# A decoder layer with sixteen experts: fp32 second layers of four experts become two-part f16, with a changed lead-in and redrawn places

## Chip, cores and metric

The kernel runs on one core of one Trainium2 chip. The time is device microseconds (us) of one execution; lower is better. The core has five engines that run their own instruction lists in order and meet through semaphores: TensorE (PE), ScalarE (ACT), VectorE (DVE), GpSimd (POOL) and SyncE (SP, which only issues DMAs). PEld is PE's weight load.

## What is computed

32 sequences of 128 tokens with 128 channels go through one layer: linear attention, cross attention to 77 context rows, and a mixture of 16 experts. Each part is added to its input and normalised. Cut to what matters here:

```python
q = gelu(x @ Wq.T + bq) + 0.21;  k = gelu(x @ Wk.T + bk) + 0.21;  v = x @ Wv.T + bv
out = rope(q) @ (rope(k).T @ v) / (q . mean(k))        # per head, 16 heads of 8
x = layernorm(x + layernorm(out + x) * gamma + beta)
x = layernorm(x + softmax((x@Wq)(ctx@Wk).T / sqrt(8)) @ (ctx@Wv) @ Wo + bo)
c = weights of the 4 best of 16 experts (softmax, renormalised), 0 for the others
for e in range(16):                                     # every expert on every token
    acc += (gelu(x @ w1[e] + b1[e]) @ w2[e] + b2[e]) * c[:, e]     # w1 128x256, w2 256x128
x = layernorm(x + acc)
```

## The kernel before

The sequences go in 8 groups of 4, so a group has 512 tokens. Three stages are in flight: while the experts of group f run, cross attention of group f+1 and linear attention of group f+2 are woven in. body(f, g, a) writes that out for each engine: 16 experts with four places each, 64 places. The dictionaries PE_AT, ACT_AT, DVE_AT and POOL_AT say at which place an engine issues each step; PE_ZERO, ACT_ZERO and so on hold for group 0. A place sets only the order on its own engine. Two bodies ahead of group 0 (FIRST, then EARLY with ONE) are the lead-in: linear attention of group 0, then cross attention of group 0 with linear attention of group 1. There PE runs idle matmuls, counted by PE_FILL0 and PE_FILL1, ahead of some steps. Groups 1 to 5 are alike (steady); group 6 has no linear attention left, group 7 only experts.

Per expert e: first (PE, L1001 to L1003) computes x2 @ w1 in three f16 products of high and low parts into the one pair of banks bH; gelu (L716, ACT) writes g32, a ring of four, and must be done before first of e+1 can write bH again; second (PE) runs three experts later (LAG) into the one bank bY; combine (L1372, DVE) multiplies by the token's weight and adds, and must be done before second of the next expert. For 12 experts (SPLIT, all but 0, 4, 8, 12) the middle layer is cut into two f16 parts: high copies g32 to gh (L705 on ACT, L1361 on DVE for experts 2, 6, 10, 14), low subtracts it from g32 into gl (L540, POOL), and second is three f16 products (L1022 to L1024). gh and gl are rings of three over the split experts. Experts 0, 4, 8 and 12 (WHOLE) skip that: second reads g32 and fp32 weights (L1026); the trace shows 16 instructions for its 8 matmuls.

Cross attention on ACT: four exponentials (L679), for which the activation table is loaded and later loaded back for gelu; on PE scores (L924), scores_t (L939), values (L962). Linear attention on PE: q (L788), kv01 and kv23 (L800, bank bE, behind the eviction of q and of v), k_mean (L810), kv (L817), den (L823), out (L830). The weights come in the lead-in: w1 in one DMA (L594), w2 in eight (L611), issued by ACT at its places W1_W and LOAD_W; each of seven quarters is cut into parts by two ACT passes (L600, L602, places HIGH_W) and a subtraction on POOL (L531, LOW_W), and the fp32 quarter of w2 is scaled by one more ACT pass (L605).

Of the kernel before, what the change touches and what calls it, by code (L numbers as in the profile page):

```python
# [90 lines left out]
DVE_AT = dict(high=3, q=23, kv01=17, kv23=22, k_rot=26, k_mean=26, kv=31, den=33, out=33, norm1=37, norm2=41,  # L91
              x1=49, v1=47, k=57, q_x=63, scores=(5, 8, 9, 11, 15, 16, 20, 20), max=22, pairs=(42, 47), wo=55,
              x2=59, x2_t=61, logits=0, weights=3, cw=11, b2=61, combine=0, finish=51, q_sin=31, sums=31, xl=1,
              cw_hl=42)
POOL_AT = dict(x_beta=31, k_rot=22, q_rot=23, res=34, norm1=39, norm2=41, x1=21, x2=57, finish=27, low=2)

PE_FIRST = dict(x_t=0, q=14, kv01=21, cx_t=26, kv23=40, v1=46, k=52, k_mean=51, kv=52, den=56, out=58, x1_t=58,
                q_x=63)
PE_EARLY = dict(scores=(0, 0, 4, 5, 5, 5, 5, 5), max_t=7, scores_t=(9, 14, 21, 30), values=(17, 30, 32, 36),
                u_t=(39, 47), ao_t=51, wo=54, x2_t=63)  # L100
PE_ONE = dict(x_t=0, q=0, kv01=0, kv23=1, k_mean=6, kv=12, den=18, out=23, cx_t=35, v1=51, k=53, x1_t=63,
              q_x=63)
PE_ZERO = dict(x_t=0, q=1, kv01=6, kv23=9, k_mean=26, kv=29, den=30, out=31, cx_t=39, v1=44, x1_t=51, k=56,
               q_x=63, scores=(4, 5, 6, 8, 13, 13, 19, 20), max_t=23, scores_t=(27, 29, 34, 36), values=(33, 35,
               38, 39), wo=50, x2_t=63, logits=0, c_t=48, b2=52, first=2, next=0, second=2, u_t=(40, 45),
               ao_t=47)
ACT_FIRST = dict(x_t=0, q=15, cx_t=24, kv23=22, k=32, x1_t=63, q_x=63)
ACT_EARLY = dict(max_t=12, scores_t=(16, 16, 20, 39), u=(32, 40), ao_t=46, x2_t=63)
ACT_ONE = dict(x_t=0, q=0, kv23=8, cx_t=43, k=53, x1_t=55, q_x=62)
ACT_ZERO = dict(x_t=0, q=0, kv23=15, cx_t=41, x1_t=55, k=57, q_x=63, max_t=25, scores_t=(27, 29, 35, 37),  # L110
                x2_t=63, weights=1, c_t=51, gelu=3, high=3, u=(37, 41), ao_t=47)
DVE_FIRST = dict(q=4, kv01=0, kv23=5, v1=31, k_rot=8, k_mean=33, q_sin=11, k=53, kv=41, den=43, out=44,
                 norm1=57, norm2=57, x1=60, q_x=61, xl=0)
# [1381 lines left out]
```

## Time and profile before

| | |
|---|---|
| median of 3 runs | 617.83 us (616.39 to 619.74) |
| span of the profiled execution | 616.8 us (no other time is listed for it) |
| busy: PE, DVE, ACT, POOL | 94%, 72%, 66%, 51% |
| lead-in, to the first layer of expert 0 of group 0 | 91.15 us |
| group 0; groups 1 to 5; group 6 | 69.85; 66.4 to 66.6; 64.54 us |
| from there to the end (group 7 and tail) | 58.9 us |

The first line of the page gives busy time and its share of the span. In the windows, each stretch has its length, then each engine's busy time and number of instructions, then the clock that was granted to PE (1.00 is 2.4 GHz, 0.50 is 1.2). In the timeline a row has start, length, engine, line, operation, what it writes and reads, and how many follow each other; in brackets the idle time ahead of it and what ended it. Lengths of matmuls contain the way through the array; distances of starts say what they cost in a row.

### The profile page before, as it was taken

To read this page: it belongs to the slowest core of one execution; us is meant where nothing else is said; L and a number is where in the kernel's file an instruction comes from. 1 tells how busy PE (TensorE), PEld (TensorE's weight loads), DVE (VectorE), ACT (ScalarE), POOL (GpSimd) and SP (SyncE) were. 2 spreads that over 40 slices of the span, in tenths; PEclk is the share of its full clock that TensorE was granted. 3 is DMA by queue.
4 is the path that set the end of the run, shared out by engine and by line. 5 is a ranking of instruction groups with operands and counts; after the bars stand their busy time and mean duration, and the time that the engine had idled before them with its cause. 6 is when DMAs were issued, how large, how long until landed. Compare 5 with 4: busy or idle time off the path is not lost. (4 is left out here: it accounts for less than half of the span.)

```text
span 616.8 us, 17220 instructions
## 1 busy us (share of the span) xinstructions
PE 578.8 (94%) x6780; PEld 414.5 (67%) x6780; DVE 445.3 (72%) x1504; ACT 405.0 (66%) x520; POOL 314.0 (51%) x199
## 2 busy tenths in 40 slices
PE   6798888999999999999999999999999988899994
PEld 2544644777677877777677767786677756585664
DVE  2467476758897888888887889788878886267456
ACT  1425754796659765886579666976588657866661
POOL 5165432646357444665357544834566536155553
PEclk9898997999999999999999999999999999899999
DMA  6540111010200030002100120003000110000000
GB/s 179 157 138 27 46 49 43 5 30 1 72 14 10 2 91 28 22 2 62 56 21 3 46 73 19 4 2 108 10 22 3 35 55 4 2 19 2 2 18 18
DMA packets 31607, 23.08 MB, mean 37 GB/s; under 512 B 2808, under 2 KB 30216, under 8 KB 31528
## 3 DMA queue, kind: packets, MB, share of 16 engines
q1 hardware_dynamic: 23801, 16.59, 9.2%
q10 hardware_dynamic: 7375, 4.97, 2.7%
q8 instruction: 54, 0.88, 0.6%
q0 software_dynamic: 352, 0.43, 0.4%
q14 instruction: 25, 0.20, 0.1%
HBM read 13.90 MB, written 5.46 MB: 31 GB/s over the span
## 5 line engine op out<-in xcount | busy, mean ns | idle before, releaser
L540 POOL TENSOR_TENSOR gl<-g,gh 128x1024 f16<-128x1024 f32 x96 | 204.1, 2135 | 176.3 <-ACT gh L705 104.3
L716 ACT ACTIVATE g<-ps,b 128x512 f32<-128x512 f32 x256 | 168.5, 686 | 91.8 <-PE ps L1003 90.4
L1372 DVE SCALAR_TENSOR_TENSOR acc<-ps,cw,acc 128x128 f32<-128x128 f32 x448 | 125.9, 344 | 67.6 <-PE ps L1024 50.9
L1022 PE MATMUL ps<-w2h,gh 128*128 128x128 f16 x768 | 133.6, 219 | 1.9 <-DVE acc L1372 1.5
L1024 PE MATMUL ps<-w2h,gl 128*128 128x128 f16 x768 | 133.4, 219 | 0.0
L1023 PE MATMUL ps<-w2l,gh 128*128 128x128 f16 x768 | 133.4, 219 | 0.0
L1001 PE MATMUL ps<-x2h,w1h 128*128 128x512 f16 x256 | 98.6, 385 | 4.8 <-ACT g L716 4.8
L1003 PE MATMUL ps<-x2h,w1l 128*128 128x512 f16 x256 | 98.0, 383 | 0.0
L1002 PE MATMUL ps<-x2l,w1h 128*128 128x512 f16 x256 | 98.0, 383 | 0.0
L1022 PEld LDWEIGHTS ps<-w2h,gh 128*128 128x128 f16 x768 | 75.1, 98 | 18.1 <-issue 10.8
L1023 PEld LDWEIGHTS ps<-w2l,gh 128*128 128x128 f16 x768 | 75.1, 98 | 5.4 <-issue 1.6
L1024 PEld LDWEIGHTS ps<-w2h,gl 128*128 128x128 f16 x768 | 75.1, 98 | 0.0
L705 ACT CAST gh<-g 128x1024 f16<-128x1024 f32 x64 | 66.9, 1045 | 1.1
L1026 PE MATMUL ps<-w,g 128*128 128x128 f32 x512 | 64.1, 278 | 0.0
L1026 PEld LDWEIGHTS ps<-w,g 128*128 128x128 f32 x512 | 60.2, 192 | 5.2 <-issue 3.7
L679 ACT ACTIVATE w_stage<-ps 77x2048 f32<-77x2048 f32 x32 | 60.0, 1874 | 4.3 <-PE ps L939 4.1
L1245 DVE TENSOR_REDUCE mx<-ps 128x8 f32<-128x616 f32 x64 | 48.6, 793 | 14.1 <-PE ps L924 14.0
L488 POOL TENSOR_TENSOR rstd<-ve,half_pow 128x4 f32<-128x4 f32 x31 | 31.8, 1025 | 46.4 <-DVE ve L1118 44.8
L1001 PEld LDWEIGHTS ps<-x2h,w1h 128*128 128x128 f16 x256 | 25.0, 98 | 32.2 <-ACT g L716 14.7
L1003 PEld LDWEIGHTS ps<-x2h,w1l 128*128 128x128 f16 x256 | 25.3, 99 | 30.9 <-issue 1.1
L762 PE MATMUL ps<-idle 128*128 128x512 f16 x143 | 37.0, 403 | 0.0
L1002 PEld LDWEIGHTS ps<-x2l,w1h 128*128 128x128 f16 x256 | 25.2, 99 | 14.4 <-issue 0.6
(189 smaller groups left out, 900.2 us busy)
## 6 DMA issues: line engine op xcount, KB each, us to landing
q_rep<-q_parts SPq DMA_DIRECT2D x24, 128.0 KB
x<-in_x SPq DMA_DIRECT2D x8, 256.0 KB, 3.6
w_stage<-in_L_ffn_w ACTq DMA_DIRECT2D x1, 2048.0 KB, 10.9
q_swap<-q SPq DMA_DIRECT2D x16, 128.0 KB, 2.1
q_parts<-qx SPq DMA_DIRECT2D x16, 128.0 KB, 2.1
...
```

What stands on the lines that cost most here:

```text
L540: pool.tensor_tensor(gl[:, j % SPLIT_RING, :, :], g32[:, e % RING, :, :], gh[:, j % SPLIT_RING, :, :], ALU.subtract).then_inc(s["lo"], 1)
L679: act.activation(prob[:, b % 2, :].rearrange("p (r n) -> p r n", r=4), ps[0:CTX, 0:4, :], ACT.Exp, scale=float(HD) ** -0.5).then_inc(s["pr ...
L705: act.copy(gh[:, j % SPLIT_RING, :, :], g32[:, e % RING, :, :]).then_inc(s["hi"], 1)
L716: act.activation(g32[:, e % RING, h, :], bH[:, h, :], ACT.Gelu, bias=b1[:, e, h:h + 1], scale=1.0 / WS).then_inc(s["gelu"], 1)
L1001: pe.matmul(bH[:, h, :], wh, x2h[:, :], start=True, stop=False)
L1002: pe.matmul(bH[:, h, :], wh, x2l[:, :], start=False, stop=False)
L1003: pe.matmul(bH[:, h, :], wl, x2h[:, :], start=False, stop=True).then_inc(s["h_p"], 1)
L1022: pe.matmul(o, ghb, w2h[:, j, h, :], start=(h == 0), stop=False)
L1023: pe.matmul(o, ghb, w2l[:, j, h, :], start=False, stop=False)
L1024: m = pe.matmul(o, glb, w2h[:, j, h, :], start=False, stop=(h == HALF - 1))
L1026: m = pe.matmul(o, g32[:, e % RING, h, tok], w2[:, j, h, :], start=(h == 0), stop=(h == HALF - 1))
L1372: m = dve.scalar_tensor_tensor(out=(acc_all if e == E - 1 else acc)[:, b, :], in0=second_bank(f, e)[:, b * P:(b + 1) * P], scalar=cw[:, b, ...
```

## The change

All 16 experts are split; WHOLE, the fp32 w2 and its scaling pass are gone. gh and gl become rings of three over all experts. DVE takes the copies of experts 2, 5, 8, 11, 14, ACT those of the other eleven. gelu waits for the subtraction four experts back instead of the second layer. w2 is loaded in four quarters, staged in the four slots of g32, and cut like w1; so there are eight high and eight low parts instead of seven. kv01 and kv23 of group 0 go to banks bY and bH[1], those of group 1 to bE and bH[1]; a step that has its own bank doesn't wait for the eviction of q or v. A gelu on one element stands on ACT right behind its first DMA issues. The places of all engines are redrawn, the loads later; PE_FILL0 and PE_FILL1 stay.

```diff
-SPLIT = tuple(e for e in range(E) if e % 4)
-WHOLE = tuple(range(0, E, 4))
-BY_VECTOR = tuple(range(2, E, 4))
-BY_SCALAR = tuple(e for e in SPLIT if e not in BY_VECTOR)
+BY_VECTOR = (2, 5, 8, 11, 14)
+BY_SCALAR = tuple(e for e in range(E) if e not in BY_VECTOR)
...
-PE_AT = dict(x_t=3, q=7, kv01=8, kv23=22, k_mean=28, kv=32, den=35, out=36, cx_t=43, v1=46, x1_t=54, k=54,
-             q_x=63, scores=(8, 8, 10, 12, 13, 14, 20, 20), max_t=26, scores_t=(29, 35, 39, 40), values=(39, 40,
-             42, 42), wo=55, x2_t=62, logits=0, c_t=57, b2=62, first=3, next=0, second=0, u_t=(43, 45), ao_t=49)
+PE_AT = dict(x_t=2, q=7, kv01=8, kv23=21, k_mean=26, kv=30, den=31, out=36, cx_t=43, v1=51, x1_t=53, k=56,
+             q_x=63, scores=(8, 8, 9, 10, 13, 14, 20, 20), max_t=25, scores_t=(29, 34, 39, 40), values=(38, 40,
+             42, 42), wo=53, x2_t=62, logits=1, c_t=59, b2=60, first=3, next=0, second=0, u_t=(42, 45), ao_t=51)
-ACT_AT = dict(x_t=3, q=5, kv23=25, cx_t=42, x1_t=54, k=55, q_x=63, max_t=27, scores_t=(32, 38, 39, 40), x2_t=62,
-              weights=0, c_t=61, gelu=1, high=3, u=(40, 45), ao_t=52)
+ACT_AT = dict(x_t=0, q=6, kv23=25, cx_t=46, x1_t=55, k=57, q_x=63, max_t=25, scores_t=(31, 38, 39, 40), x2_t=61,
+              weights=2, c_t=59, gelu=1, high=3, u=(40, 42), ao_t=54)
...
-HIGH_W = (44, 56, 67, 68, 68, 76, 122)
-LOW_W = (76, 78, 80, 80, 92, 96, 124)
-SCALE_W = (119,)
-LOAD_W = (8, 29, 45, 57)
-W1_W = (6,)
-ROWS_W = (17, 59)
+HIGH_W = (49, 66, 67, 68, 70, 72, 73, 99)
+LOW_W = (68, 77, 79, 89, 93, 113, 114, 117)
+LOAD_W = (43, 44, 55, 57)
+W1_W = (32,)
+ROWS_W = (37, 40)
...
+        def keys_bank(a, j):
+            if isinstance(a, int) and a < 2:
+                return ((bY, bE)[a], bH[:, 1, :])[j]
+            return bE
...
+            act.wait_ge(s["i_ones"], 2)
+            act.activation(half_pow[0:1, B:B + 1], half_pow[0:1, 0:1], ACT.Gelu).then_inc(s["i_set"], 1)
...
             def high(f, e):
                 since(act, "gelu", HALF * (E * f + e + 1))
-                if j >= SPLIT_RING:
-                    since(act, "y_p", E * f + SPLIT[j - SPLIT_RING] + 1)
-                else:
-                    since(act, "y_p", E * (f - 1) + SPLIT[j - SPLIT_RING] + 1)
-                act.copy(gh[:, j % SPLIT_RING, :, :], g32[:, e % RING, :, :]).then_inc(s["hi"], 1)
+                since(act, "y_p", E * f + e - SPLIT_RING + 1)
+                act.copy(gh[:, (E * f + e) % SPLIT_RING, :, :], g32[:, e % RING, :, :]).then_inc(s["hi"], 1)
...
-                        since(act, "y_p", n - RING + 1)
+                        since(act, "lo", n - RING + 1)
...
-                        if j == 0:
-                            since(pe, "qg", a + 1)
-                        else:
-                            since(pe, "v", 2 * a + 1)
+                        if keys_bank(a, j) is bE:
+                            if j == 0:
+                                since(pe, "qg", a + 1)
+                            else:
+                                since(pe, "v", 2 * a + 1)
...
             def second(f, e):
-                        if e in SPLIT:
-                            ghb, glb = gh[:, j % SPLIT_RING, h, tok], gl[:, j % SPLIT_RING, h, tok]
-                            pe.matmul(o, ghb, w2h[:, j, h, :], start=(h == 0), stop=False)
-                            pe.matmul(o, ghb, w2l[:, j, h, :], start=False, stop=False)
-                            m = pe.matmul(o, glb, w2h[:, j, h, :], start=False, stop=(h == HALF - 1))
-                        else:
-                            m = pe.matmul(o, g32[:, e % RING, h, tok], w2[:, j, h, :], start=(h == 0), stop=(h == HALF - 1))
+                        ghb, glb = gh[:, slot, h, tok], gl[:, slot, h, tok]
+                        pe.matmul(o, ghb, w2h[:, e, h, :], start=(h == 0), stop=False)
+                        pe.matmul(o, ghb, w2l[:, e, h, :], start=False, stop=False)
+                        m = pe.matmul(o, glb, w2h[:, e, h, :], start=False, stop=(h == HALF - 1))
```

## Rows read from the trace of the kernel before

**Rows 1.** The page: busy us, share, instructions; granted clock in 40 slices.

```profile
PE 578.8 (94%) x6780; PEld 414.5 (67%) x6780; DVE 445.3 (72%) x1504; ACT 405.0 (66%) x520; POOL 314.0 (51%) x199
...
PEclk9898997999999999999999999999999999899999
```

**Rows 2.** Windows: the lead-in, a steady group, group 6.

```profile
0.00:91.15 91.15, 75.37 (x613) 43.88 (x614) 48.11 (x140) 41.46 (x52) 42.02 (x45) 0.94 0.35 101
...
294.04:360.47 66.43, 65.69 (x830) 49.36 (x828) 54.98 (x187) 48.10 (x62) 36.24 (x22) 1.00 0.12 33
...
493.34:557.88 64.54, 58.80 (x763) 42.06 (x759) 39.68 (x138) 45.03 (x55) 28.40 (x16) 0.97 0.07 19
```

**Rows 3.** Groups by line over the span: count, busy us, mean ns of one.

```profile
L540 POOL TENSOR_TENSOR gl<-g,gh 128x1024 f16<-128x1024 f32 x96 | 204.1, 2135 | 176.3 <-ACT gh L705 104.3 <-DVE gh L1361 71.9
L716 ACT ACTIVATE g<-ps,b 128x512 f32<-128x512 f32 x256 | 168.5, 686 | 91.8 <-PE ps L1003 90.4
...
L705 ACT CAST gh<-g 128x1024 f16<-128x1024 f32 x64 | 66.9, 1045 | 1.1
...
L1361 DVE CAST gh<-g 128x1024 f16<-128x1024 f32 x32 | 22.3, 696 | 0.0
```

**Rows 4.** Timeline of PE in a steady group: a split block, and expert 7's stretch.

```profile
308.40 0.22 PE L1022 MATMUL ps<-w2h,gh 128*128 128x128 f16 x1
...
309.74 0.38 PE L1001 MATMUL ps<-x2h,w1h 128*128 128x512 f16 x1
...
316.48 0.39 PE L1001 MATMUL ps<-x2h,w1h 128*128 128x512 f16 x1
...
317.78 0.95 PE L810 MATMUL ps<-mean_col,kg 128*128 128x1 f32 x8
318.59 2.03 PE L1026 MATMUL ps<-w,g 128*128 128x128 f32 x16
320.56 0.42 PE L939 MATMUL ps<-q_rep,k_rep 32*77 32x128 f16 x16
```

**Rows 5.** Timeline of PE in group 7: one slot with an fp32 block.

```profile
577.43 0.38 PE L1001 MATMUL ps<-x2h,w1h 128*128 128x512 f16 x1
...
578.90 2.02 PE L1026 MATMUL ps<-w,g 128*128 128x128 f32 x16
580.76 0.38 PE L1001 MATMUL ps<-x2h,w1h 128*128 128x512 f16 x1
```

**Rows 6.** Windows: from expert 7's first layer to expert 11's, steady group and group 6.

```profile
316.48:338.50 22.02, 21.47 (x347) 16.91 (x345) 17.12 (x60) 20.25 (x20) 13.90 (x9) 1.00 0.05 16
515.62:538.51 22.89, 19.37 (x311) 13.47 (x309) 7.96 (x34) 20.24 (x20) 7.36 (x4) 0.93 0.01 3
```

**Rows 7.** Timeline of ACT in the steady group: expert 7's gelu and its copy.

```profile
317.34 1.33 ACT L716 ACTIVATE g<-ps,b 128x512 f32<-128x512 f32 x2 [0.18 <-PE ps L1003]
318.70 1.05 ACT L705 CAST gh<-g 128x1024 f16<-128x1024 f32 x1
```

**Rows 8.** Timelines of DVE and POOL: a small write alone and beside a subtraction.

```profile
34.66 0.17 DVE L1118 TENSOR_SCALAR ve<-mv 128x4 f32<-128x4 f32 x1
...
332.14 2.13 POOL L540 TENSOR_TENSOR gl<-g,gh 128x1024 f16<-128x1024 f32 x1 [0.57 <-ACT gh L705]
...
332.99 1.31 DVE L1118 TENSOR_SCALAR ve<-mv 128x4 f32<-128x4 f32 x1
```

**Rows 9.** Timeline of ACT in the lead-in: issues of loads, first gelu.

```profile
9.84 5.90 ACTq L611 DMA_DIRECT2D w<-in_L_ffn_w  x2
...
17.12 0.69 ACT L631 ACTIVATE qg<-ps,bq 128x512 f32<-128x512 f32 x1
...
29.89 0.93 ACTq L611 DMA_DIRECT2D g<-in_L_ffn_w  x2
```

**Rows 10.** Timeline of PE in the lead-in: idle matmuls, then kv01.

```profile
11.56 2.75 PE L762 MATMUL ps<-idle 128*128 128x512 f16 x12
...
17.86 0.35 PE L800 MATMUL ps<-wkvh,xh 128*128 128x256 f16 x1 [3.55 <-ACT qg L631]
```

More of the change, by code:

```diff
@@ L91 @@
[L91 to L97, printed above, removed]
-                q_x=63)
@@ L99 @@
[L99 to L105, printed above, removed]
-               ao_t=47)
@@ L107 @@
[L107 to L113, printed above, removed]
@@ L114 @@
-DVE_EARLY = dict(scores=(0, 0, 0, 0, 0, 0, 0, 9), max=12, pairs=(26, 27), wo=55, x2=61, x2_t=63)
-DVE_ONE = dict(q=0, kv01=0, kv23=6, k_rot=14, k_mean=14, q_sin=16, kv=16, den=20, out=24, norm1=24, v1=34,
-               norm2=26, k=38, x1=35, q_x=62, xl=0)
-DVE_ZERO = dict(high=3, q=2, kv01=8, kv23=16, k_rot=25, k_mean=24, kv=27, den=29, out=29, norm1=31, norm2=38,
-                x1=46, v1=45, k=56, q_x=63, scores=(4, 5, 10, 11, 11, 16, 18, 18), max=20, pairs=(43, 44),
-                wo=53, x2=59, x2_t=62, logits=2, weights=3, cw=11, b2=58, combine=1, finish=45, q_sin=13,
-                sums=35, xl=0, cw_hl=23)
@@ new lines @@
+ACT_AT = dict(x_t=0, q=6, kv23=25, cx_t=46, x1_t=55, k=57, q_x=63, max_t=25, scores_t=(31, 38, 39, 40), x2_t=61,
+              weights=2, c_t=59, gelu=1, high=3, u=(40, 42), ao_t=54)
+DVE_AT = dict(high=3, q=17, kv01=14, kv23=21, k_rot=26, k_mean=25, kv=27, den=34, out=36, norm1=37, norm2=43,
+              x1=51, v1=51, k=57, q_x=63, scores=(5, 6, 9, 11, 14, 15, 20, 20), max=23, pairs=(43, 48), wo=56,
+              x2=59, x2_t=62, logits=0, weights=5, cw=10, b2=62, combine=0, finish=48, q_sin=32, sums=26, xl=1,
+              cw_hl=47)
@@ new lines @@
+POOL_AT = dict(x_beta=25, k_rot=21, q_rot=29, res=31, norm1=41, norm2=41, x1=10, x2=54, finish=31, low=3)
+PE_FIRST = dict(x_t=0, q=16, kv01=26, cx_t=40, kv23=35, v1=49, k=53, k_mean=43, kv=52, den=55, out=56, x1_t=60,
+                q_x=63)
+PE_EARLY = dict(scores=(1, 1, 1, 1, 1, 1, 3, 3), max_t=8, scores_t=(8, 13, 22, 32), values=(16, 26, 36, 38),
+                u_t=(37, 41), ao_t=44, wo=58, x2_t=61)
+PE_ONE = dict(x_t=0, q=0, kv01=0, kv23=0, k_mean=4, kv=13, den=13, out=14, cx_t=40, v1=42, k=46, x1_t=55,
+              q_x=61)
@@ new lines @@
+PE_ZERO = dict(x_t=0, q=1, kv01=7, kv23=9, k_mean=28, kv=28, den=30, out=31, cx_t=39, v1=43, x1_t=51, k=55,
+               q_x=63, scores=(4, 5, 5, 6, 8, 8, 19, 20), max_t=23, scores_t=(27, 28, 34, 36), values=(33, 35,
+               38, 39), wo=48, x2_t=63, logits=0, c_t=47, b2=50, first=2, next=0, second=2, u_t=(40, 43),
+               ao_t=47)
+ACT_FIRST = dict(x_t=6, q=16, cx_t=29, kv23=27, k=42, x1_t=51, q_x=63)
+ACT_EARLY = dict(max_t=7, scores_t=(11, 21, 22, 35), u=(35, 36), ao_t=46, x2_t=63)
@@ new lines @@
+ACT_ONE = dict(x_t=0, q=3, kv23=7, cx_t=37, k=41, x1_t=57, q_x=58)
+ACT_ZERO = dict(x_t=0, q=1, kv23=19, cx_t=39, x1_t=57, k=56, q_x=63, max_t=24, scores_t=(26, 27, 35, 37),
+                x2_t=63, weights=1, c_t=50, gelu=2, high=3, u=(37, 39), ao_t=48)
+DVE_FIRST = dict(q=11, kv01=1, kv23=13, v1=30, k_rot=21, k_mean=15, q_sin=26, k=40, kv=31, den=35, out=50,
+                 norm1=50, norm2=54, x1=58, q_x=59, xl=0)
+DVE_EARLY = dict(scores=(0, 0, 2, 3, 4, 4, 9, 10), max=13, pairs=(28, 33), wo=43, x2=45, x2_t=63)
@@ new lines @@
+DVE_ONE = dict(q=5, kv01=0, kv23=0, k_rot=18, k_mean=15, q_sin=18, kv=18, den=20, out=23, norm1=24, v1=38,
+               norm2=24, k=42, x1=40, q_x=50, xl=0)
+DVE_ZERO = dict(high=3, q=6, kv01=8, kv23=15, k_rot=25, k_mean=26, kv=27, den=27, out=30, norm1=31, norm2=40,
+                x1=47, v1=47, k=54, q_x=63, scores=(6, 7, 10, 11, 11, 16, 16, 18), max=19, pairs=(40, 42),
+                wo=53, x2=59, x2_t=63, logits=3, weights=3, cw=8, b2=56, combine=1, finish=50, q_sin=12,
+                sums=39, xl=0, cw_hl=23)
@@ L533, in low @@
             def low(f, e):
-                j = SPLIT.index(e)
                 if e in BY_VECTOR:
@@ L547, in body @@
                         at = main
-                        if f is not None and p % PLACES == at["low"] and e in SPLIT:
+                        if f is not None and p % PLACES == at["low"]:
                             low(f, e)
@@ L1006, in second @@
                 n = E * f + e
[L1007 to L1014 removed]
+                slot = n % SPLIT_RING
+                since(pe, "lo", n + 1)
                 if second_bank(f, e) is bY:
```

59 lines of the change are left out of this document (21 added, 38 removed).

## The prediction

> **What bounds the kernel now.** I read the page's busy shares first: TensorE (PE) is busy 94% of the span, its clock at full speed in nearly every slice [rows 1]. Read alone, that says: what comes off PE comes off the time. The windows of single groups qualify it [rows 2]. A steady group (groups 1 to 5, one row stands for five that agree to 0.2 us) takes 66.43 us with PE busy 65.69. Group 6 has no linear attention left to do, so PE is busy only 58.80, that is 6.9 us less, yet it takes 64.54: 1.9 less. So something else is nearly as long. The windows of one stretch show what. I call it the zone: from the first layer of expert 7 to that of expert 11. There ScalarE (ACT) runs the four softmax exponentials, with four table loads, between the gelus. In a steady group the zone is 22.02 us with ACT busy 20.25; in group 6 it has 2.1 us less of PE work, ACT is busy 20.24, and it takes no less, 22.89 at a granted clock of 0.93 [rows 6]. The rest of a steady group, 66.43 - 22.02 = 44.41 us, is PE's: its blocks there follow each other with hardly a gap. So a group is an ACT stretch of 22 and a PE stretch of 44. The lead-in ahead of the first expert is 91.15 us, a serial chain in which PE is kept warm by idle matmuls. The profiled span, 616.8, lies 1.0 below the median of the runs, 617.8; no other time is listed for that execution. I sum against the span and add 1.0.
>
> **1. Second layers of experts 0, 4, 8, 12.** Removed: per group four blocks of 16 fp32 instructions. One runs from 318.59 to 320.56, 1.97 us [rows 4], one in the last group from 578.90 to 580.76, 1.86 [rows 5]; what follows it makes the difference. Added: four blocks of 24 f16 matmuls, 308.40 to 309.74, 1.34 us [rows 4]. Gain 0.52 to 0.63 a block, I take 0.54 over all: 32 x 0.54 = 17.3 us of PE work. What it is worth depends on where the block lies. Expert 4's lies in the zone (the very block at 318.59), where ACT sets the end: nothing. Experts 0, 8 and 12 lie in the PE stretch: 3 x 0.54 = 1.6. But the redrawn places also move PE's k_mean from behind expert 7's first layer (28) to ahead of it (26), out of the zone into the PE stretch: 318.59 - 317.78 = 0.81 us [rows 4]. Left: 0.8 a group. I allow 0.25 for new waits (kv and den now stand next to each other, 30 and 31, so that den waits for VectorE's mask of kv; their group of gaps lies in the zone, with ACT as cover, but only just) and take 0.55 for each of groups 1 to 5: 2.8. Bounds per group: 2.2 (all four count, if the zone shortens too) and -1.0 (see the third rival).
>
> **2. ACT.** Splitting 16 experts instead of 12, with five instead of four on VectorE, adds three f16 copies of 1.045 us per group to ACT (8 to 11) [rows 3]. ACT has 66.43 - 48.10 = 18.3 us idle in a steady group [rows 2], but only 1.8 of it in the zone [rows 6]. The added copies lie outside it (experts 0, 4, 6, 10 and 12 come to ACT, 5 and 11 leave it; 10's stands at the zone's end, behind gelu 10). Inside, the list is as before: copies of experts 7 and 9, four exponentials, four table loads, gelus 7 to 10. One thing is new there: a copy now waits until the second layer three experts back is done (ring of three over all experts; before, three split experts back was four experts back). For expert 7 the gelu began at 317.34 and the copy at 318.70, right behind it [rows 7]; now it waits for expert 4's second layer, which with 1.34 ends about 316.48 + 1.30 + 1.34 = 319.1, plus 0.2: 0.6 us later, and the table load, the exponential and gelu 8 stand behind it on ACT. In exchange PE reaches expert 9's first layer sooner behind gelu 8 (it was PE that was late there), about 0.7. So the zone stays at 22.0, between 21.3 and 23.
>
> **3. GpSimd and VectorE.** Four more subtractions of 2.135 us a group on GpSimd (POOL) [rows 3]: 36.2 + 8.5 = 44.8 of 66 us, still not the bound; between its release and its use lie three first and two second layers, 3 x 1.30 + 2 x 1.34 = 6.6 [rows 4], for a copy and a subtraction of 3.2. VectorE (DVE) gets one more copy of 0.696 [rows 3], on 55.0 of 66.4 [rows 2]. But the two get in each other's way. A DVE write of 128x4 that takes 0.17 us alone [rows 8] took 1.31 when it came while POOL subtracted (332.14 to 334.27), and ended with it [rows 8]. The Trainium skill, Advanced Engine Details and Errata, section VectorE Performance Modes, has a rule that speaks against this change: two-port VectorE instructions and GpSimd instructions block each other, as they share the second SBUF port. By that rule the extra subtractions block extra DVE work; the third rival prices it from rows.
>
> **4. Last group.** No attention, each expert is first layer, second layer, combine. Four blocks at 1.86 - 1.34 = 0.52: 2.1 us [rows 4, 5]. ACT's 2 x 0.686 + 1.045 = 2.4 and POOL's 2.1 per expert [rows 3] stay under a slot without the fp32 block, 580.76 - 577.43 - 0.52 = 2.8 [rows 5].
>
> **5. Group 6 and group 0.** Group 6: three blocks outside the zone and no k_mean: 1.5. Group 0: same edits, but its second and third experts wait for the q_rep copies and lose clock, which the change leaves; I take 1.0, between -1 and 3.
>
> **6. Lead-in.** Before: ACT issues the w1 load early and then sits 5.90 us in the issue of two w2 loads, loads a table, and does the first gelu at 17.12 [rows 9]; the k and v matmuls wait for it, as they share its bank, and start at 17.86 [rows 10]. After: weight loads come later, the table is in place early, and kv01 and kv23 of groups 0 and 1 have own banks. Then kv01 stands only behind its 12 idle matmuls, which ended at 11.56 + 2.75 = 14.3 [rows 10]: 3.6 us sooner. The gelu can run soon after 11.6, where q's matmuls end, ahead of need. What is late next: VectorE's evictions, then the same chain. Against that: the last four w2 issues now stand on ACT between the copy of x1 and that of q, 2 x 0.93 [rows 9], part of it beside PE's q matmul: I take 0.8 lost. In the second lead-in pass two high parts instead of one stand ahead of the first exponential (two passes of 1.05, a copy like that of rows 3), but the mask of maxima comes earlier, and the w2 rescale with its last high part no longer stands near the end. Sum: 3.5 gained, between 1 (loads now collide with the k and q copies through DRAM) and 4.5.
>
> **Sum.** 616.8 - 3.5 - 1.0 - 2.8 - 1.5 - 2.1 = 605.9, plus 1.0: **607 us**. Own range of this case, from the bounds of lead-in, group 0 and steady waits: 600 to 612.
>
> **Rivals.**
> First, PE is the bound all through: then 17.3 + 3.5 = 20.8 come off, 597. For it: 94% busy; the places are redrawn, and work may move into the zone's gaps. Against: the two zones of rows 6.
> Second, the lead-in doesn't get shorter (a later wait, on the q_rep copies or the exponentials, takes its place): 607 + 3.5 = 610.5. For it: the idle matmuls, 19 ahead of group 1's q among them, are unchanged.
> Third, slower: low parts on POOL and two-port work on DVE block each other where a combine stands behind it. The second layers share one PSUM bank, so PE waits for the combine. Price: a DVE copy or moment that meets a running subtraction waits half to all of its length, 1.1 to 2.1 us. One such wait a group on the path, and a late copy on ACT (0.6), is 2.2 x 8 = 17.6: 607 + 17.6 = 624. It decides from 10.9 / 8 = 1.4 us a group. For it: 1.31 in rows 8, and POOL's share grows by a quarter. Against: DVE's idle time, 11 us a group, takes most of it now. By the rule of the Trainium skill named above it would be likelier than I make it; the trace shows such blocking, but not yet on PE.
> Fourth, the clock: with PE idle longer in the zone, the clock falls there in steady groups too, as in group 6: 22.89 - 22.02 = 0.9 [rows 6], up to twice that, in five groups: 612 to 616.
>
> **How the numbers follow.** Chances: forecast 0.50, first 0.16, second 0.12, third 0.12, fourth 0.10. The likeliest gives 607. The range of 8 in 10 takes in the first rival's 597 with its spread and the fourth's end: 595 to 618. This kernel's runs spread by 0.5%, so I call within 0.5% (614.7 to 620.9) the same. Faster: forecast, first, second and half of the fourth, 0.79; same 0.11; slower 0.10.
>
> **What would show it.** The zone at 22 us with ACT busy over 20: step 1 and 2 right; at 20 or less, the first rival. Steady period 65.9 (64.2 by the first, over 67 by the third). First layer of expert 0 at 87.6, kv01 at 14.3. Last group 2.81 per expert in every slot. DVE's 128x4 writes staying under 0.6 on average, POOL's subtractions at 2.1. Wrong if ACT's exponentials start closer together, or if the group's gaps move to PE waits on the low parts.

## The result, and the profile after

The changed kernel takes 669.1 us (median of 4 runs, 666.7 to 671.7), the kernel before 618.3 in the same set: ratio 1.085, interval 1.080 to 1.089. Forecast was 607, with 595 to 618 as range. The profiled execution has 668.8 us and a span of 667.0, 50.2 more than the span before. Further down, a time without an interval is that of one execution unless it is said otherwise; of before_new_steady two were taken, in a slower and a faster state (649.9 and 639.0 us), and its trace is that of the slower.

The page of the changed kernel, to be read beside [rows 1]: busy time and share of each engine, and the granted clock in 40 slices.

```profile
PE 586.0 (88%) x7036; PEld 411.4 (62%) x7036; DVE 512.1 (77%) x1512; ACT 426.0 (64%) x545; POOL 383.6 (58%) x232
...
PEclk9988689999899899999999999999889989898999
```

PE has 6 points of its share less. POOL has its 32 added subtractions; DVE grew almost without added work, by 66.8 us for eight more instructions. The windows say where: lead-in, group 1, a steady group at full clock (group 3), its zone, group 5, group 6, and group 7 with the tail, as in [rows 2, 6].

```profile
0.00:96.72 96.72, 81.11 (x614) 47.58 (x614) 49.76 (x143) 40.34 (x53) 42.71 (x45) 0.89 0.34 96
...
165.08:240.53 75.45, 67.94 (x862) 49.42 (x859) 64.47 (x188) 51.13 (x65) 45.15 (x26) 0.95 0.08 23
...
312.87:385.26 72.39, 64.87 (x861) 47.39 (x859) 64.88 (x188) 50.98 (x65) 44.99 (x26) 1.00 0.10 30
339.48:361.40 21.92, 20.39 (x346) 15.61 (x345) 17.90 (x52) 20.38 (x20) 18.35 (x11) 1.00 0.02 4
...
458.82:533.81 74.99, 67.29 (x857) 49.52 (x855) 65.18 (x189) 51.02 (x65) 43.69 (x26) 0.95 0.08 24
533.81:603.87 70.06, 60.65 (x794) 42.75 (x792) 46.72 (x140) 47.20 (x58) 38.46 (x20) 0.93 0.06 17
603.87:667.00 63.13, 49.55 (x542) 34.21 (x538) 40.19 (x136) 31.77 (x45) 36.57 (x20) 0.96 0.03 10
```

The zone is 21.92, as before. Group 3 is 72.39 for 66.43, all of it in the PE stretch (50.5 for 44.4), and DVE is busy 64.88 for 54.98 with one instruction more (0.70): 9.2 us of lengthening in one group. The balance against the span before: lead-in +5.6, group 0 -1.5, groups 1 to 5 together +36.4, group 6 +5.5, group 7 and tail +4.2; sum +50.2.

The five groups are not alike: 75.45, 72.34, 72.39, 73.56 and 74.99 us. Groups 2 and 3 have a granted clock of 1.00, groups 1, 4 and 5 of 0.95, 0.98 and 0.95, and these three are 6.9 us longer together than three like group 3. In group 1 PE waits 1.19 and 0.38 us for two maxima that stand on DVE behind a 128x4 write of 2.13 us; it is busy 2.47 of the 4.04 us from 172.36 on, and in the next 5.60 us the clock is 0.70, a mean of its two levels. Group 3 has the same two waits and keeps 1.00; why stays open.

Groups of DVE instructions by line and shape, changed kernel (count, busy, mean ns): fin, the last norm's output; resg, a step of the first norm; q_cos, a product for the rotation of q; ps, a sum of the router's softmax that is scaled. The same groups have 342, 341, 693 and 170 ns in the kernel before:

```profile
L1401 DVE TENSOR_SCALAR fin<-acc_all,mv,rstd 128x128 f32<-128x128 f32 x28 | 24.3, 928 | 0.0
L1176 DVE SCALAR_TENSOR_TENSOR resg<-res,mv,wide 128x128 f32<-128x128 f32 x32 | 20.8, 709 | 0.0
L1126 DVE TENSOR_TENSOR q_cos<-q,cst 128x512 f32<-128x512 f32 x8 | 14.6, 1824 | 0.3
L1315 DVE TENSOR_SCALAR ps<-ps_ 128x4 f32<-128x4 f32 x8 | 11.9, 1483 | 0.3
```

None of them was changed. The timelines of DVE, POOL and PE in group 3 show what happens to one (start, length; in brackets the wait ahead):

```profile
320.16 2.13 DVE L1315 TENSOR_SCALAR ps<-ps_ 128x4 f32<-128x4 f32 x1
...
330.19 1.11 DVE L1356 SCALAR_TENSOR_TENSOR acc<-ps,cw,acc 128x128 f32<-128x128 f32 x4
331.22 0.46 DVE L1123 TENSOR_SCALAR q<-qg 128x512 f32<-128x512 f32 x1
331.71 2.50 DVE L1126 TENSOR_TENSOR q_cos<-q,cst 128x512 f32<-128x512 f32 x1
334.14 1.49 DVE L1233 TENSOR_REDUCE mx<-ps 128x8 f32<-128x616 f32 x2
335.55 0.59 DVE L1356 SCALAR_TENSOR_TENSOR acc<-ps,cw,acc 128x128 f32<-128x128 f32 x2
```

```profile
320.13 2.13 POOL L542 TENSOR_TENSOR gl<-g,gh 128x1024 f16<-128x1024 f32 x1 [1.80 <-ACT gh L701]
...
327.17 6.50 POOL L542 TENSOR_TENSOR gl<-g,gh 128x1024 f16<-128x1024 f32 x3 [3.68 <-DVE gh L1345]
```

```profile
336.81 0.22 PE L1012 MATMUL ps<-w2h,gh 128*128 128x128 f16 x1 [1.78 <-DVE acc L1356]
```

The 128x4 write begins with a subtraction and ends with it (322.29 and 322.26). q_cos begins inside the third of three subtractions (end 333.67) and ends 0.54 behind it. Behind q_cos on DVE stand two maxima and the combine, and PE's next second layer waits 1.78 us for that combine, since they share a bank. The combine itself (330.19, read from PSUM) ran beside a subtraction in 1.11 for four, as it does without one. In the same group a cast, resg, fin, a 128x4 write of the moments, x2n and cw_hl are lengthened too: some ten instructions.

Over the whole span, the waits of PE ahead of the second layer, kernel before and changed kernel:

```profile
L1022 PE MATMUL ps<-w2h,gh 128*128 128x128 f16 x768 | 133.6, 219 | 1.9 <-DVE acc L1372 1.5
```

```profile
L1012 PE MATMUL ps<-w2h,gh 128*128 128x128 f16 x1024 | 185.1, 224 | 21.3 <-DVE acc L1356 19.6
```

The combine is not the only way to PE: its waits for the maxima went from 1.8 to 13.6 us, for x1 from 0.8 to 11.7, for kv from 0.4 to 6.0. For a low part of POOL it waits 0.2 us in all.

Theory: DVE instructions whose operands all lie in SBUF are held while a POOL subtraction runs. Rivals: A, the redrawn order costs the time by itself; B, ACT's copy waits for the second layer three back; C, POOL's own time to the low part.

### The profile page after: what moved, and what is told of

Read it like the earlier page. It is cut to its first block and busy times, and to the rows that moved or that the text cites. A ratio compares the mean times of both kernels' runs of the same rounds, so it can differ in the third digit from the quotient of the medians.

```text
span 667.0 us, 17829 instructions
## 1 busy us (share of the span) xinstructions
PE 586.0 (88%) x7036; PEld 411.4 (62%) x7036; DVE 512.1 (77%) x1512; ACT 426.0 (64%) x545; POOL 383.6 (58%) x232
## 5 line engine op out<-in xcount | busy, mean ns | idle before, releaser
L542 POOL TENSOR_TENSOR gl<-g,gh 128x1024 f16<-128x1024 f32 x128 | 274.4, 2154 | 117.5 <-DVE gh L1345 62.3
L1012 PE MATMUL ps<-w2h,gh 128*128 128x128 f16 x1024 | 185.1, 224 | 21.3 <-DVE acc L1356 19.6
L1013 PE MATMUL ps<-w2l,gh 128*128 128x128 f16 x1024 | 184.9, 224 | 0.0
L1014 PE MATMUL ps<-w2h,gl 128*128 128x128 f16 x1024 | 184.8, 223 | 0.0
L1356 DVE SCALAR_TENSOR_TENSOR acc<-ps,cw,acc 128x128 f32<-128x128 f32 x448 | 125.5, 341 | 63.4 <-PE ps L1014 63.1
L1012 PEld LDWEIGHTS ps<-w2h,gh 128*128 128x128 f16 x1024 | 102.7, 100 | 49.4 <-issue 39.2
L701 ACT CAST gh<-g 128x1024 f16<-128x1024 f32 x88 | 91.9, 1044 | 34.6 <-PE ps L1014 34.3
L1013 PEld LDWEIGHTS ps<-w2l,gh 128*128 128x128 f16 x1024 | 102.7, 100 | 7.3 <-issue 2.2
L1014 PEld LDWEIGHTS ps<-w2h,gl 128*128 128x128 f16 x1024 | 102.8, 100 | 0.0
L959 PE MATMUL ps<-w_stage,v_pad 77*32 77x128 f32 x1024 | 35.7, 287 | 2.7 <-DVE oz L1169 2.5
L1345 DVE CAST gh<-g 128x1024 f16<-128x1024 f32 x40 | 33.5, 837 | 2.0 <-ACT g L712 2.0
```

Source lines behind the costliest of these rows:

```text
L542: pool.tensor_tensor(gl[:, slot, :, :], g32[:, e % RING, :, :], gh[:, slot, :, :], ALU.subtract).then_inc(s["lo"], 1)
L701: act.copy(gh[:, (E * f + e) % SPLIT_RING, :, :], g32[:, e % RING, :, :]).then_inc(s["hi"], 1)
L1012: pe.matmul(o, ghb, w2h[:, e, h, :], start=(h == 0), stop=False)
L1013: pe.matmul(o, ghb, w2l[:, e, h, :], start=False, stop=False)
L1014: m = pe.matmul(o, glb, w2h[:, e, h, :], start=False, stop=(h == HALF - 1))
L1356: m = dve.scalar_tensor_tensor(out=(acc_all if e == E - 1 else acc)[:, b, :], in0=second_bank(f, e)[:, b * P:(b + 1) * P], scalar=cw[:, b, ...
```

## Experiments on the steady groups

**narrow_low.** The subtraction covers 2x32 of its columns.

```diff
-pool.tensor_tensor(gl[:, slot, :, :], g32[:, e % RING, :, :], gh[:, slot, :, :], ALU.subtract)
+pool.tensor_tensor(gl[:, slot, :, 0:32], g32[:, e % RING, :, 0:32], gh[:, slot, :, 0:32], ALU.subtract)
...
```

> The changed kernel, but GpSimd's subtraction for the low part of gelu covers 2x32 of its 2x512 columns; the rest of the low part stays at the zero it is given once at the start, so most of the low part is left out of the result. Every wait, every place and every other instruction stays. Theory (VectorE instructions are held until a running GpSimd subtraction ends; the lengthening of VectorE's instructions is 80 us over the changed kernel's span and about 12 us in one steady group of 72.4): the subtraction falls from 2.13 us to about 0.4, the means of fin, resg, q_cos and the sum of softmax fall to those of the kernel before (0.34, 0.34, 0.69, 0.17), a steady group takes 65 to 67 us and the whole 618 to 630. Rival A (the redrawn order of instructions itself costs the time, whatever GpSimd does): groups stay at 71 to 73, the whole at 655 to 669. Rival B (ScalarE's copy waits for the second layer three experts back, 34 us in all): as A, 660 to 669, with that wait still over 30 us.

617.4 us (the kernel before 615.5 beside it). Its windows (lead-in, a steady group, group 6, group 7 with tail) and two of its groups of instructions:

```profile
0.00:96.75 96.75, 80.66 (x613) 47.05 (x614) 49.74 (x143) 40.49 (x53) 45.42 (x46) 0.88 0.35 96
362.90:428.82 65.92, 63.91 (x862) 47.40 (x860) 53.63 (x190) 50.80 (x65) 15.30 (x25) 1.00 0.11 34
494.49:558.65 64.16, 57.36 (x795) 40.80 (x792) 40.22 (x140) 47.17 (x58) 8.18 (x19) 0.97 0.06 19
558.65:615.50 56.85, 48.12 (x542) 32.82 (x538) 34.29 (x136) 31.79 (x45) 7.41 (x19) 0.97 0.04 11
```

```profile
L1178 DVE SCALAR_TENSOR_TENSOR resg<-res,mv,wide 128x128 f32<-128x128 f32 x32 | 9.3, 349 | 0.0
L1403 DVE TENSOR_SCALAR fin<-acc_all,mv,rstd 128x128 f32<-128x128 f32 x28 | 7.7, 339 | 0.0
```

51.5 us of the span are gone, with the same order and the same waits; its groups 1 to 5 take 65.7 to 66.3 us, all at a granted clock of 1.00, so the fallen clock went with the long subtractions. A and B fall as main causes; ACT's wait of B is still there (30.3 us) and costs nothing. This run alone can't part the hold from C, as it shortens POOL's work too.

**hold_probe.** The disputed cost by itself; the kernel leaves out all of the layer. The plan of the probes, without its waits:

```diff
+for i, (kind, n) in enumerate(plan):     # kind: alone, sub, pow; n: ten DVE forms
+    pool.memset(tick[:, :], 0.0).then_inc(s["go"], 1)   # ACT copies 128x308, then DVE runs form n
+    if kind == "sub": pool.tensor_tensor(gl[:, :], g32[:, :], gh[:, :], ALU.subtract)
+    if kind == "pow": pool.tensor_tensor(rstd[:, :], base[:, :], half_pow[:, :], ALU.pow)
+    ...
```

> All of the reference's computation is left out; the output is zeros. Ten forms of VectorE instruction that the kernel uses are each run three times: alone, 0.5 to 1 us into a GpSimd subtraction of 128x1024 (2.13 us), and 0.5 to 1 us into a GpSimd power of 128x4 (1.05 us). No two of the instructions touch the same tile and none waits for GpSimd. Theory (a VectorE instruction whose operands all lie in SBUF is held until the GpSimd instruction ends): beside the subtraction the additions and products from SBUF (128x512 addition, fin's and resg's 128x128, the 128x4 addition, the 128x512 product, the cast) take 0.9 to 1.6 us longer than alone, and those that read PSUM (the combination, the maximum, the low part of x) take the same as alone, as does bn_stats; beside the power nothing or at most 0.5 us is added. Rival (they only share bandwidth): beside the subtraction every SBUF form grows by its own share, at most to twice its time alone, and the 128x4 addition by under 0.1 us.

DVE's timeline: three of the ten forms alone, the same three beside the subtraction, one beside the power. Below it the POOL instructions that ran beside ve, q_cos, acc and, in the power's turn, q_cos.

```profile
11.83 0.17 DVE L179 TENSOR_SCALAR ve<-col 128x4 f32<-128x4 f32 x1 [0.64 <-ACT act_out L212]
12.64 0.69 DVE L180 TENSOR_TENSOR q_cos<-one,two 128x512 f32<-128x512 f32 x1 [0.64 <-ACT act_out L212]
...
17.63 0.35 DVE L184 SCALAR_TENSOR_TENSOR acc<-ps,col,two 128x128 f32<-128x128 f32 x1 [0.64 <-ACT act_out L212]
...
25.81 1.62 DVE L179 TENSOR_SCALAR ve<-col 128x4 f32<-128x4 f32 x1 [0.64 <-ACT act_out L212]
28.11 2.14 DVE L180 TENSOR_TENSOR q_cos<-one,two 128x512 f32<-128x512 f32 x1 [0.68 <-ACT act_out L212]
...
38.38 0.35 DVE L184 SCALAR_TENSOR_TENSOR acc<-ps,col,two 128x128 f32<-128x128 f32 x1 [1.61 <-ACT act_out L212]
...
48.85 0.69 DVE L180 TENSOR_TENSOR q_cos<-one,two 128x512 f32<-128x512 f32 x1 [1.02 <-ACT act_out L212]
```

```profile
25.29 2.12 POOL L225 TENSOR_TENSOR gl<-g,gh 128x1024 f16<-128x1024 f32 x1
...
27.59 2.12 POOL L225 TENSOR_TENSOR gl<-g,gh 128x1024 f16<-128x1024 f32 x1
...
37.85 2.12 POOL L225 TENSOR_TENSOR gl<-g,gh 128x1024 f16<-128x1024 f32 x1
...
48.32 1.01 POOL L227 TENSOR_TENSOR rstd<-base,half_pow 128x4 f32<-128x4 f32 x1
```

The 128x4 write takes 1.62 for 0.17 and ends at 27.43, the subtraction at 27.41: held, not slowed. Six forms with all operands in SBUF behave so (1.62 to 2.15 us, one measurement each); the combine, the maximum and the low part of x, which read PSUM, take the same as alone. So does bn_stats, though it reads SBUF: the theory is too wide there. Beside the power no DVE form is lengthened; one of the ten powers, the one beside the cast, took 1.26 us for 1.01. So the hold exists with no shared tile and no semaphore between the two. The Trainium skill, SBUF — State Buffer, section Who interferes with whom, says this: the pair of ports that VectorE shares with GpSimd is an exclusive lock, held for the whole instruction, and a VectorE instruction needs it in its two-port modes or, beside a GpSimd instruction that reads SBUF, with two SBUF inputs. The probe agrees for the subtraction; for the power, 1.01 us long, it shows no hold of VectorE.

**low_in_two** (narrowing without leaving anything out).

```diff
+for part in range(2):
+    cols = slice(part * T // 2, (part + 1) * T // 2)
+    m = pool.tensor_tensor(gl[:, slot, :, cols], g32[:, e % RING, :, cols], gh[:, slot, :, cols], ALU.subtract)
+m.then_inc(s["lo"], 1)
```

> The changed kernel with each low-part subtraction of GpSimd in two instructions of 128x512, the semaphore on the second; the same arithmetic. Theory (a held VectorE instruction gets in when the running GpSimd instruction ends): a hold is at most the length of one piece, 1.1 to 1.3 us for 2.13, so half of the lengthening goes, a steady group takes 67 to 70 us and the whole 635 to 655. Rival A (order alone): 665 to 675. Rival C (GpSimd's own time to the low part sets the second layer): each subtraction takes about 0.4 us longer in sum and the whole grows, to 672 to 690.

654.1 us, POOL's two pieces 2 x 1.19 for 2.15. C falls: POOL got slower and the kernel faster by 15. But a steady group is 71.7, not 67 to 70, only 0.7 less than group 3 of the changed kernel. Of the 14.8 us of span, groups 1 to 5 give 10.4, and 6.9 of these are clock: all five have 1.00 here. DVE is busy 504.1: the single hold is shorter (q_cos 1216 ns in the mean for 1824), but more instructions are caught (of resg 12 for 6 over the span, of cw_hl 11 for 6), with POOL busy 404.7 for 383.6.

**Number or order.** Three kernels, each with the four steady tables exchanged as a whole:

```diff
-PE_AT = dict(x_t=2, q=7, kv01=8, kv23=21, k_mean=26, kv=30, den=31, ...)   # and ACT_AT, DVE_AT, POOL_AT
+PE_AT = dict(x_t=3, q=7, kv01=8, kv23=22, k_mean=28, kv=32, den=35, ...)   # or the other way round
```

> The changed kernel with the places of the kernel before in its steady groups (the four tables PE_AT, ACT_AT, DVE_AT, POOL_AT); sixteen split experts, sixteen subtractions a group and the new lead-in stay. Theory in its first form (the number of subtractions decides): still 4 more subtractions, still holds of 2.13 us; a steady group takes 69 to 73 us, the whole 650 to 670. Theory in its second form (which VectorE instructions are issued while a subtraction runs decides, and the redrawn places put fin, resg, q_cos and the sum of softmax there): a steady group takes 65 to 67.5 us, the whole 625 to 640, and the means of fin and resg fall from 0.93 and 0.71 to under 0.5.

> The kernel before (twelve split experts, its own lead-in) with the places of the changed kernel in the steady groups. With it each of two numbers of subtractions stands in each of two orders: 12 and 16, old and new places. Theory (a hold needs a subtraction beside the VectorE instruction, and the new places put them side by side): fin, resg, q_cos and the sum of softmax are lengthened where the slot's expert is split, so more than half of the 6 us a group come back, steady group 69 to 72, whole 635 to 655. Rival (the four added subtractions alone carry the loss, and the new places are good ones for twelve): steady group 65.5 to 67.5, whole 612 to 625.

> The changed kernel with GpSimd's subtraction narrowed to 2x32 columns (the rest of the low part is left out and stays zero) and with the old places in the steady groups. Theory (order matters only by what it puts beside a subtraction): without holds the old order and the new one (65.9 us a steady group) differ little, 65 to 66.4 us, the whole 614 to 620. Rival (the order has a price of its own): the old order is 1 us a group or more better than 65.9, under 64.9, the whole 606 to 612, or worse, over 67.

639.7 us, 644.4 (median of 639.0 and 649.9) and 619.2 (eight executions, 618.7 to 622.6). The windows of a steady group, one from each kernel, in this order:

```profile
373.77:442.81 69.04, 64.35 (x861) 47.55 (x859) 59.02 (x188) 50.30 (x65) 44.15 (x26) 1.00 0.11 32
```

```profile
233.06:305.39 72.33, 68.01 (x830) 50.35 (x828) 60.77 (x188) 48.23 (x62) 35.93 (x22) 0.98 0.10 30
```

```profile
365.87:432.65 66.78, 64.09 (x861) 47.46 (x859) 53.66 (x188) 50.28 (x65) 15.16 (x25) 1.00 0.11 33
```

| steady group, us | 12 subtractions | 16 | 16 narrowed |
|---|---|---|---|
| old order | 66.4 | 69.0 | 66.8 |
| new order | 70.2 to 72.3 | 72.3 to 75.4 | 65.9 |

With 16 narrowed ones the new order is the better one, by 0.9. With long ones it is the worse one: by 3.4 at 16 in the groups at full clock (72.4), and by 4.6 at 12 in a group at full clock (71.0). That last figure is less sure: the execution of 639.0 us is 23.2 over the kernel before beside it (615.8), which leaves at most about 4.6 for each of five groups, an estimate. So neither the number of subtractions nor the order alone carries the loss: the new order has SBUF-only DVE work beside subtractions. old_steady_places shows both parts, as fin falls to 464 ns and resg to 402. Of the 44.6 us that groups 0 to 7 lost (50.2 less the lead-in's 5.6), the old steady order gives back 30.0; the other 14.6 it keeps, and its narrowed version loses them.

**ring_four** (SPLIT_RING = 4 instead of 3).

> The changed kernel with four buffers for the high and low parts of gelu instead of three, so that ScalarE's copy waits for the second layer four experts back and not three. Theory (VectorE is held by GpSimd): the copy's wait of 34 us goes for the most part, the whole stays within 662 to 672. Rival B (the ring of three sets the pace): 1.5 to 4 us a group go, the whole 637 to 657.

668.2. ACT's copies, changed kernel and this one:

```profile
L701 ACT CAST gh<-g 128x1024 f16<-128x1024 f32 x88 | 91.9, 1044 | 34.6 <-PE ps L1014 34.3
```

```profile
L701 ACT CAST gh<-g 128x1024 f16<-128x1024 f32 x88 | 91.9, 1045 | 1.4
```

34.3 us of waiting are gone and the time is the same: a wait on an engine that is not late. B falls.

**before_low_in_two** (the kernel before, its subtractions in two).

> The kernel before with each of its twelve low-part subtractions a group in two GpSimd instructions of 128x512; nothing else is changed. Theory (a VectorE instruction is held until the running GpSimd instruction ends): the lengthening of VectorE's instructions, 12.3 us over the span here, falls by about half, of which little lies on the path: 612 to 616. Rival C (GpSimd's own time to the low part matters): 1.19 a piece by the run with two pieces, so 2.4 for 2.13 and 617 to 625.

618.5 us, ratio 0.999 (0.995 to 1.003). The lengthening did not fall by half (DVE is busy 447.2 for 445.3), so the run says nothing of shorter holds. It shows that 12 subtractions in two pieces cost the old order nothing; that its holds stand where nobody waits is argued and not shown.

## Experiments on the lead-in

The table has the kernel before, the changed one and seven others. Times in us from the profiled executions: start of ACT's q for the scores, of the first scores, of the first exponential, of expert 0, of group 1's expert 0.

| kernel | q | scores | exp | expert 0 | group 1 |
|---|---|---|---|---|---|
| before | 43.6 | 50.6 | 65.2 | 91.2 | 161.0 |
| changed | 41.4 | 49.9 | 65.5 | 96.7 | 165.1 |
| all_old_places | 44.3 | 51.4 | 66.2 | 101.2 | 170.0 |
| before_banks_table | 46.7 | 53.7 | 68.6 | 98.7 | 164.8 |
| before_leadin | 37.7 | 50.8 | 67.3 | 93.2 | 159.8 |
| before_late_loads | 37.4 | 44.4 | 65.7 | 91.6 | 158.1 |
| before_late_weights | 37.6 | 44.6 | 64.3 | 101.3 | 166.8 |
| after_first_low_later | 39.2 | 47.4 | 64.1 | 95.9 | 164.2 |
| after_early_old | 38.8 | 46.7 | 61.3 | 93.8 | 162.1 |

Each row is one execution. In before_low_in_two, whose lead-in is that of the kernel before, q is at 45.8, expert 0 at 95.2 and group 1 at 161.7: without an edit the first moves by 2 us, the second by 4, so the last is the better measure. Four more kernels with the changed lead-in (narrow_low, low_in_two, old_steady_places, ring_four) have expert 0 at 96.0 to 99.0 and group 1 at 164.6 to 167.9.

**The three edits put into the kernel before.** Banks and early table; then the later loads too; then the second weights' loads behind the first scores; then ACT's work on the weights behind its copy of group 1's k.

```diff
+LOAD_W = (57, 43, 44, 55); W1_W = (32,); ROWS_W = (37, 40); HIGH_W = (49, 56, ...)   # before_leadin
+LOAD_W = (66, 65, 65, 65); since(act, "s_p", 1)   # before_late_loads, the rest as before_leadin
+LOAD_W = (74, 73, 73, 73); HIGH_W = (49, 56, 76, 76, 105, 111, 122); LOW_W = (76, 78, 80, 80, 107, 112, 124)   # before_late_weights, the rest as before_late_loads
```

> The kernel before with two edits of the change alone: k and v of the first two groups in banks of their own, and the gelu table loaded at the start; every place, the loads and the twelve split experts stay. Prediction's step on the lead-in (an earlier k and v, no table load on ScalarE's path): expert 0 at 87 to 90 for 91.15, the whole 2 to 4 us under the kernel before. Its second rival (lead-in not shorter, as the order of the places or the scores' chain binds): expert 0 at 90.5 to 92, within 1 us of the kernel before.

> The kernel before with all three of the change's edits to the lead-in: banks for k and v of the first two groups, the early gelu table, and the later loads (first weights' loads at place 32, second weights' at 43 to 57, the rows at 37 and 40); order of steps and twelve split experts as before. With the first two edits alone q came at 18.1 us and nothing was gained. Theory (the loads issued on ScalarE ahead of q set the start, and the later loads free it): q's gelu at 11 to 13 us, first norm 3 to 5 us earlier than 39.9, scores at 46 to 49 for 50.6, the whole 612 to 616. Prediction's second rival (what is gained early is lost again before the scores or behind them): scores at 49 to 52, the whole 616 to 621.

> The kernel before with the change's three lead-in edits (banks, early gelu table, later loads), and the second weights' eight loads held back on ScalarE's queue until the first block of scores is done. With the loads at places 43 to 57 q for the scores came at 37.7 us (43.55 in the kernel before) but the scores at 50.8 (50.56), with the DMA engines full from 25 to 41. Theory (the loads take the transfer time that the spread of k and q needs): q for the scores at 37 to 38.5, scores 7 to 8 us behind it as in the kernel before, so at 44 to 46.5, expert 0 at 86 to 90, the whole 609 to 614. Rival (something else holds the scores to 50, or the late weights then hold expert 0): scores at 49 to 51, or expert 0 at 92 to 98, the whole 615 to 621.

> The kernel with the second weights' loads held back until the first scores (scores at 44.4, copy of the maxima at 59.7, expert 0 at 91.6, 615.7 us), with ScalarE's loads moved behind its copy of group 1's k, two of the first weights' parts behind the copy of the maxima, and the second weights' parts into the waits behind the last exponential. Theory (ScalarE's queue took what the early scores gave): the copy of the maxima at 52.5 to 55, the first exponential at 58 to 61, expert 0 at 84 to 87, the whole 607 to 612. Rival (another queue, or the late weight parts, hold it): expert 0 at 89 to 94, the whole 613 to 619.

Ratios to the kernel before, in this order: 0.998 (0.994 to 1.001), 0.998 (0.996 to 1.001), 1.001 (0.998 to 1.004), 1.011 (1.008 to 1.015). The later loads are what frees the start (first gelu at 18.1 without, 11.3 with them), and q comes 5.8 us sooner. Then the scores came no sooner, and the windows from 25 to 41 us of before_leadin and before_late_loads show why (last two columns: DMA share, GB/s):

```profile
25.00:41.00 16.00, 11.99 (x55) 5.28 (x54) 9.82 (x35) 5.69 (x8) 10.02 (x7) 0.96 1.09 308
```

```profile
25.00:41.00 16.00, 15.16 (x72) 6.86 (x70) 10.07 (x36) 6.05 (x8) 10.01 (x7) 1.00 0.54 173
```

With the loads out of the way q to scores takes 7.0 us instead of 13.1. The gain is then lost on ACT: it stands 5.6 us in issuing those loads and 6.1 in three weight parts, ahead of the copy of k (56.56) for which PE's step before the maxima's transpose waits.

```profile
44.80 3.75 ACTq L620 DMA_DIRECT2D g<-in_L_ffn_w  x6
48.59 1.80 ACTq L620 DMA_DIRECT2D w<-in_L_ffn_w  x2
...
56.56 0.61 ACT L647 ACTIVATE kg<-kb 128x512 f32<-128x512 f32 x1
```

before_late_weights moved these off; the maxima's copy came at 56.07 (59.67). Then two weight subtractions stood on POOL until 62.98 ahead of group 1's k, for which PE waited 3.1 us, and another until 90.24 ahead of a norm: expert 0 at 101.3. No version here beats the kernel before beyond its spread.

**The changed lead-in.** after_first_low_later: LOW_W = (81, 81, 81, 89, ...). after_early_old: besides, the EARLY and ONE tables of before. all_old_places: every table of before, HIGH_W and LOW_W with an eighth entry. after_more_fill: PE_FILL1 with den=4 and out=2.

> The changed kernel with the first three low weight parts of GpSimd moved behind its step on x1 (places 81 for 68, 77 and 79), so that none runs while VectorE makes x1 of group 0 (2.57 us from the first to the last of its four, for 0.77 in the kernel before). Theory: x1 of group 0 takes 1.1 us in all, q for the scores comes 1.5 to 2 us earlier than 41.4, the scores at 48 to 49 for 49.9, the whole 665 to 668. Rival (the loads of the second weights behind it, 2 us on ScalarE's queue, or the spread of k set the scores): scores at 49.5 to 50.5, the whole 668 to 671.

> The changed kernel with the first three low weight parts behind x1 (run before: scores at 47.4, expert 0 at 95.9, 668.8 us) and, of the lead-in, the places of the kernel before behind the norms: those of group 0's scores to its second norm and those of group 1's attention. The places of group 0's attention, the loads and the weights keep the change's places. Theory (the new order runs group 1's denominators and product ahead of group 0's first values, which puts the third exponential 6.6 us behind the first for 4.8): 4.8 to 5 us from first to third exponential, expert 0 at 41 to 44 us behind the scores, at 89 to 92, the whole 662 to 666. Rival (the eighth weight part or the half clock takes it whatever the order): expert 0 46 to 49 us behind the scores, the whole 667 to 671.

> The changed kernel with every place of the kernel before, those of the steady groups, of group 0 and of the lead-in (with two more entries for the weight parts, which are now eight); sixteen split experts, the banks for k and v and the early gelu table stay. It is the kernel with the old steady places (639.7 us, first layer of expert 0 at 97.65) but for the lead-in and group 0. Theory for the lead-in (its loss of 5.6 us lies in the redrawn lead-in places: TensorE runs at a granted clock of 0.5 to 0.57 from 68 to 72 and from 76 to 84 us, where the kernel before has it from 76 to 80 alone): the half clock is gone but for some 4 us, expert 0 starts at 88 to 92 and the whole takes 629 to 635. Rival (the banks, the early table or the eighth weight part cost it): expert 0 at 95 to 98, the whole 636 to 641.

> The changed kernel with six more filler matrix products in the lead-in (four ahead of the denominators, two ahead of the attention's product of group 1), where TensorE idles 0.9 us from 65.7 to 66.5, just ahead of the half clock. Theory (the idle times there bring the clock down, and the half clock then doubles the blocks behind it): the half clock from 68 on becomes shorter, expert 0 starts at 91 to 95 for 96.7, the whole 664 to 668. Rival (the order of the steps sets the start, the clock is incidental): expert 0 at 96 to 98, 668 to 671.

668.8 and 670.3 (medians of two), 643.2 and 670.8 us. The hold is in the lead-in too: x1 of group 0, changed kernel and after_first_low_later.

```profile
34.68 2.90 DVE L1195 TENSOR_SCALAR x<-y,mv,rstd 128x128 f32<-128x128 f32 x4 [1.13 <-POOL rstd L490]
```

```profile
35.20 1.11 DVE L1195 TENSOR_SCALAR x<-y,mv,rstd 128x128 f32<-128x128 f32 x4 [1.13 <-POOL rstd L490]
```

That gave 2.5 us at the scores and 0.8 at expert 0, the latter within the spread. With the old order behind it the third exponential follows the first by 4.8 for 6.6, as expected, but x2n met a weight's subtraction (2.90 for 1.1) and the clock was 0.83 from 61 to 81: expert 0 47.1 behind the scores, not 41 to 44. Group 1 starts 3.0 us sooner than in the changed kernel, but the whole is no shorter (groups 1 to 5 take 372.3 us for 368.7). In all_old_places x2n met two of them (5.72) and expert 0 came at 101.2, later than both of its expectations: the redrawn places alone are not what the lead-in lost. The windows from 67 to 87 us of the changed kernel and of the kernel before show the clock (0.66 and 0.91):

```profile
67.00:87.00 20.00, 18.54 (x227) 13.76 (x226) 10.29 (x39) 10.51 (x12) 11.93 (x8) 0.66 0.07 22
```

```profile
67.00:87.00 20.00, 17.89 (x245) 12.97 (x245) 12.94 (x52) 11.30 (x13) 5.72 (x6) 0.91 0.12 34
```

With more fill the clock of that stretch is 0.83 and expert 0 starts at 97.7, no sooner. How much of the lead-in's 5.6 us is clock and how much order stays open.

## Why the prediction was wrong

- **Step 3 failed.** Its share was right (POOL 44.8 forecast, 44.99 measured), but "still not the bound" was concluded from it, and the hold was put to the third rival at a chance of 0.12 with "one such wait a group on the path". In the forecast's sum the hold has no term. One group has some ten, 9.2 us more than before in all, and 6.5 lie on the path at full clock (72.4 for the forecast 65.9); the clock that fell behind such waits takes another 6.9 over groups 1, 4 and 5. The rival's price was 2.2 a group. Its mechanism is the one at work, wider than its words "two-port work": the probe has products of two SBUF inputs held alike. Its 624 was too low by 45. "DVE's idle time takes most of it" failed since the held instruction isn't where the idle time is: the combine, the maxima or x1 stand right behind it on DVE, and PE behind them.
- **Step 1 held, below the hold.** Forecast for groups 1 to 5 was -2.8 in all. narrow_low, with the same order: 329.47 for 332.34, -2.9. The parts of that term were not measured singly.
- **Step 2 held.** Zone 21.92 at ACT 20.38 in groups 1 to 4; 24.09 in group 5, at a granted clock of 0.93. The ring's wait is real and free (ring_four).
- **Step 4 held without holds, not with them.** -2.1 forecast; narrow_low 56.85 for 58.9; in the changed kernel 63.1.
- **Step 5, half.** Group 0 gave -1.5 (forecast -1.0), but that is luck: it hangs on the one profile of the kernel before. Six kernels with the old order in group 0 and twelve split experts take 65.6 to 68.0 us there, less than the changed kernel's 68.4. Group 6 gave -0.4 in narrow_low for -1.5: oversized by 1.1. With holds +5.5.
- **Step 6 failed, by 9.1 us** (expert 0 at 96.7 for 87.6): the term of 3.5 gained measured 5.6 lost. kv01 came at 13.39, sooner than the forecast 14.3 and 4.5 sooner than before. What failed is "then the same chain". Of the 4.5 us, 2.2 are left at q, 0.6 at the scores and none at the first exponential; from there to expert 0 another 5.3 are lost (31.2 for 26.0), at a granted clock of 0.76 for 0.93. The variants show what can take such a gain: the second weights' loads take the transfers of k and q, the weights' parts stand in ACT's queue and hold DVE. How the 9.1 divide among these and the clock stays open.
- **Rivals.** The first fell: zone at 22. The fourth did not come as told: in groups 1 to 4 the zone keeps a clock of 1.00, and only group 5 loses 2.2 us there; what else the clock cost lies outside the zone. The second (lead-in not shorter) came true beside the third.

In sum narrow_low is the forecast but for the lead-in and group 6: 607 + 9.1 + 1.1 = 617.2; measured 617.4. That it fits so well is partly luck: group 0 gave 0.6 more than forecast, and the time lies 1.9 above the span where 1.0 had been added.
